# Experts' rows transposed by pairs of 32-row runs, with a new order of the gathers, scatters and weight splits

**Profiler page.** How to read it: one execution, slowest core, us unless ns; L and a number is a source line. 1 busy time by engine, 2 the same in 40 slices (tenths; PEclk the granted TensorE clock), 3 DMA queues, 4 the chain that set the end, 5 groups by cost and what they waited for, 6 DMA issues and landing times.

```text
span 10391.2 us, 164567 instructions
## 1 busy us (share of the span) xinstructions
PE 9303.1 (90%) x44592; PEld 7771.0 (75%) x44593; DVE 6707.5 (65%) x11579; ACT 4619.4 (44%) x7714; POOL 5543.7 (53%) x5081
## 2 busy tenths in 40 slices
PE   7888888888885899988999999999889998899988
PEld 5666666666664788877888787888777887788877
DVE  7888888888884555555555555555555555565554
ACT  6776776776772333333333333333333333333332
POOL 2443443443444556656656665565666656655564
PEclk9999999999997999999999999999999999999999
DMA  1111111111112455454555554555444554554553
GB/s 72 36 40 34 36 40 34 36 40 34 36 36 71 100 111 119 103 104 103 106 105 118 106 107 103 122 106 102 99 103 103 108 112 91 120 108 102 120 105 71
DMA packets 582615, 884.11 MB, mean 85 GB/s; under 512 B 321809, under 2 KB 395537, under 8 KB 582034
## 3 DMA queue, kind: packets, MB, share of 16 engines
q0 software_dynamic: 209920, 604.72, 27.8%
q1 hardware_dynamic: 372242, 274.31, 10.7%
HBM read 1031.23 MB, written 375.92 MB: 135 GB/s over the span
## 4 chain that ended last, share of the span: by engine, by line
PE 47%; issue 7%; DVE 5%; another core or an unknown queue 3%; POOL 3%; DMA 2%; ACT 1%; DVEq 0%; POOLq 0%; ACTq 0%; SPq 0%
PE bank L1490 31%; PE bank L1513 15%; DMA xg<-xn_rows,gather_row 2%; DVE xT L1398 2%; POOL xg L1285 2%; POOL out_rows L1297 1%; DVE gu_lo L1409 1%; DVE xT_lo L1403 1%; DVE h_lo L1426 1%; DVE h L1421 1%; DVE h_hi L1424 0%; DVE rows_out L1433 0%; ACT gu_hi L1334 0%; ACT xT_hi L1327 0%
## 5 line engine op out<-in xcount | busy, mean ns | idle before, releaser
L1285 POOL DMA_INDIRECT xg<-xn_rows,gather_row x2304 | 2744.6, 1191 | 2304.5 <-PE bank L1490 1139.4
L1490 PE MATMUL bank<-xT_hi,gu_hi 128*128 128x512 f32 (+2 forms) x6912 | 2598.1, 376 | 427.3 <-DVE gu_lo L1409 323.0
L1490 PE MATMUL bank<-xT_lo,gu_hi 128*128 128x512 f32 (+2 forms) x6912 | 2585.3, 374 | 0.0
L1490 PE MATMUL bank<-xT_hi,gu_lo 128*128 128x512 f32 (+2 forms) x6912 | 2582.5, 374 | 0.0
L1297 POOL DMA_INDIRECT out_rows<-rows_out,entry_now x576 | 1520.9, 2641 | 591.2 <-DVE rows_out L1433 316.5
L1490 PEld LDWEIGHTS bank<-xT_hi,gu_hi 128*128 128x128 f32 x6912 | 1331.0, 193 | 605.7 <-issue 434.7
L1345 ACT ACTIVATE gated<-bank 128x512 f32<-128x512 f32 x432 | 258.7, 599 | 3382.6 <-PE bank L1490 3060.3
L1490 PEld LDWEIGHTS bank<-xT_lo,gu_hi 128*128 128x128 f32 x6912 | 1331.2, 193 | 162.3
L1490 PEld LDWEIGHTS bank<-xT_hi,gu_lo 128*128 128x128 f32 x6912 | 1329.1, 192 | 162.6
L1513 PE MATMUL bank<-d_hi,h_hi 128*128 128x512 f32 x3162 | 1258.2, 398 | 132.6 <-DVE h_lo L1426 94.7
L1398 DVE STREAM_TRANSPOSE xT<-xg 128x512 f32<-128x512 f32 x1152 | 717.0, 680 | 897.9 <-DMA xg<-xn_rows,gather_row 897.9
(11 more groups left out here) (157 smaller groups left out, 15360.4 us busy)
## 6 DMA issues: line engine op xcount, KB each, us to landing
gu_raw<-in_L_ffn_gate_proj SPq DMA_DIRECT2D x576, 384.0 KB
gu_raw<-in_L_ffn_up_proj SPq DMA_DIRECT2D x576, 384.0 KB
d_raw<-in_L_ffn_down_proj SPq DMA_DIRECT2D x144, 1536.0 KB
xg<-xn_rows,gather_row POOLq DMA_INDIRECT x2304
x_t<-in_x SPq DMA_DIRECT2D x64, 512.0 KB
out_rows<-x SPq DMA_DIRECT2D x64, 512.0 KB, 2.7
xn_rows<-xn SPq DMA_DIRECT2D x64, 512.0 KB
entry_in<-slot_table SPq DMA_DIRECT2D x580, 4.0 KB
```

The source lines that it names most:

```text
L1285: pool.indirect_dma_start(out=xg[:, m, :], out_offset=None, in_=quarter_rows, in_offset=bass.IndirectOffsetOnAxis(ap=gather_row[:, m:m + 1 ...
L1490: last = nc.tensor.matmul(bank[:, 0:cols], w[:, c, n, j * P:(j + 1) * P], v[:, c, 0:cols], start=(c == 0 and w is gu_hi and v is xT_hi), s ...
```

**Old kernel.**

| what | before |
|---|---|
| median of 3 runs | 10411.94 us (10385.25 to 10425.42) |
| the profiled execution's own time | 10392.92 us |
| its span | 10391.2 us |
| mean granted TensorE clock | 0.958 |
| busy share of the span: PE, DVE, ACT, POOL | 90%, 65%, 44%, 53% |
| gather L1285 on POOL | x2304, mean 1191 ns |
| scatter L1297 on POOL | x576, mean 2641 ns |
| transpose L1398 on DVE | x1152, mean 680 ns |
| 5000 to 7000 us: PE busy, DMA share | 1915.37 us, 0.52 |
| 7000 to 9000 us: PE busy, DMA share | 1831.87 us, 0.50 |

**Reference program.**

```python
x = x + attention(layernorm(x), ctx)
x2d = layernorm(x).reshape(T, 1024)                    # T = 8192
weights, experts = top_k(softmax(x2d @ gate_kernel), 8)   # normalised to sum 1
# rows sorted by expert, each expert e with its own rows:
w0 = rows @ gate_proj[e]          # 1024 x 384
w1 = rows @ up_proj[e]            # 1024 x 384
y  = (silu(w0) * w1) @ down_proj[e]   # 384 x 1024
x = x + sum over the 8 of weights * y
```

**Change tried.** Rows are transposed two runs at a time (for all eight column blocks) instead of one column block at a time (for all sixteen runs), and each pair of gathers of the next tile waits only for the transpose of its own pair. The count from TensorE goes. GpSimd issues all 16 gathers of a tile and then 4 scatters, where it had gathers between the scatters. ScalarE and VectorE split the next tile's weights (j = 0, 1) before the third silu and the first output rows, and j = 2 right after them; before, j = 0 came after the second quarter and j = 1, 2 at the start of the next tile. SyncE loads gate and up together ahead of the entries, and waits for the down weights at the end of its tile. In the schedule, an expert's last tiles are the short ones instead of its first; the number of each size is the same.

```diff
-            do(dve.tensor_reduce(mark[:, 1, :], spared[:, :, 1:LESS:2], AX.X, ALU.add))
-            do(dve.tensor_tensor(mark[:, 0, :], halves[:, :], mark[:, 1, :], ALU.subtract))
+            do(dve.tensor_reduce(pairs[:, :], spared[:, :, 1:LESS:2], AX.X, ALU.add))
+            do(dve.tensor_tensor(whole[:, :], tiles[:, :], halves[:, :], ALU.subtract))
+            do(dve.tensor_tensor(mark0[:, 0, :], whole[:, :], pairs[:, :], ALU.add))
+            do(dve.tensor_tensor(mark0[:, 1, :], tiles[:, :], pairs[:, :], ALU.subtract))
+            do(dve.tensor_scalar(mark[:, :, :], mark0[:, :, :], 0.0, None, ALU.max))
...
-            do(dve.tensor_tensor(smaller[:, :, :], index[:, :].unsqueeze(1).to_broadcast([P, 2, SCHED_COLS]),
-                                 tile_mark[:, :, :], ALU.is_lt))
-            do(dve.tensor_tensor(over[:, :, :], index[:, :].unsqueeze(1).to_broadcast([P, 2, SCHED_COLS]),
-                                 tile_mark[:, :, :], ALU.min))
+            do(dve.tensor_tensor(past[:, :, :], index[:, :].unsqueeze(1).to_broadcast([P, 2, SCHED_COLS]),
+                                 tile_mark[:, :, :], ALU.subtract))
+            do(dve.tensor_scalar(smaller[:, :, :], past[:, :, :], 0.0, None, ALU.is_ge))
+            do(dve.tensor_scalar(over[:, :, :], past[:, :, :], 0.0, None, ALU.max))
...
-        PACES = MC * (DC - 1)
-        GATHERS_AT_PACE = (11, 13, 15, 17, 19, 21)
-        GATHERS_BETWEEN = ((0, 9), (9, 11), (11, 13), (13, 15))
-        assert PACES == 21
...
-        gathered, scattered = sem("gathered"), sem("scattered")
+        gathered, scattered = [sem(f"gathered{n}") for n in range(PAIRS)], sem("scattered")
...
 
             def tile(t):
-                entries, expert, rows = scheduled(t, FIRST_ROW, TABLE_PAD), expert_of(t - 1), rows_of(t - 2)
-                load_entries(t, entries)
-                load_gate_or_up(t - 1, 0, expert)
-                load_rows(t - 2, rows)
-                load_gate_or_up(t - 1, 1, expert)
-                load_down(t - 1, expert)
+                load_entries(t)
+                load_gate_up(t - 1)
+                load_rows(t - 2)
+                load_down(t - 1)
+                hold(d_loaded, 16 * t)
...
-            def gather(t, runs):
-
-                if runs[0] == 0:
-                    hold(rows_made, t + 1)
-                    hold(xt_ready, DC * t)
-                for m in runs:
-                    if m < len(GATHERS_AT_PACE):
-                        hold(gu_pace, PACES * (t - 2) + GATHERS_AT_PACE[m])
+            def gather(t):
+
+                hold(rows_made, t + 1)
+                for m in range(RUNS):
+                    pair, second = divmod(m, 2)
+                    if not second:
+                        hold(xt_ready, PAIRS * (t - 1) + pair + 1)
                     pool.indirect_dma_start(
                         out=xg[:, m, :], out_offset=None, in_=quarter_rows,
                         in_offset=bass.IndirectOffsetOnAxis(ap=gather_row[:, m:m + 1], axis=0),
-                        bounds_check=KQ * (T + SLOT_ROWS) - 1, oob_is_err=True).then_inc(gathered, 16)
...
-            def scatter(t, q):
-
-                if q == 0:
-                    hold(entry_kept, 16 * 2 * KQ * (t + 1))
-                    hold(scattered, 16 * Q * t)
-                hold(left_ready, Q * t + q + 1)
-                hold(right_ready, Q * t + q + 1)
-                pool.indirect_dma_start(
-                    out=out, out_offset=bass.IndirectOffsetOnAxis(ap=entry_now[:, q, 0:1], axis=0),
-                    in_=rows_out[:, q, :], in_offset=None, bounds_check=T + SLOT_ROWS - 1, oob_is_err=True,
-                    compute_op=ALU.add).then_inc(scattered, 16)
...
+                        bounds_check=KQ * (T + SLOT_ROWS) - 1, oob_is_err=True).then_inc(gathered[pair], 16)
+
+            def scatter(t):
+
+                hold(entry_kept, 16 * 2 * KQ * (t + 1))
+                hold(scattered, 16 * Q * t)
+                for q in range(Q):
+                    hold(left_ready, Q * t + q + 1)
+                    hold(right_ready, Q * t + q + 1)
+                    pool.indirect_dma_start(
+                        out=out, out_offset=bass.IndirectOffsetOnAxis(ap=entry_now[:, q, 0:1], axis=0),
+                        in_=rows_out[:, q, :], in_offset=None, bounds_check=T + SLOT_ROWS - 1, oob_is_err=True,
+                        compute_op=ALU.add).then_inc(scattered, 16)
...
             def tile(t):
-                for q in range(Q):
-                    gather(t, range(*GATHERS_BETWEEN[q]))
-                    scatter(t - 2, q)
-                gather(t, range(GATHERS_BETWEEN[Q - 1][1], RUNS))
+                gather(t)
+                scatter(t - 2)
...
-            def start_of(t):
-                for j in range(1, MC):
-                    gate_up_hi(t, j)
+            def tile(t):
                 for k in range(MC):
-                    down_hi(t, k)
-                for j in range(MC):
-                    silu(t, j)
-
-            def tile(t):
-                start_of(t - 1)
-                for q in range(Q):
-                    left_rows(t - 1, q)
-                    for c in (2 * q, 2 * q + 1):
-                        x_hi(t, c)
-                    if q == 1:
-                        gate_up_hi(t, 0)
+                    down_hi(t - 1, k)
+                silu(t - 1, 0)
+                silu(t - 1, 1)
+                gate_up_hi(t, 0)
+                gate_up_hi(t, 1)
+                silu(t - 1, 2)
+                left_rows(t - 1, 0)
+                gate_up_hi(t, 2)
+                for c in range(DC):
+                    x_hi(t, c)
+                    if c in ROWS_AFTER:
+                        left_rows(t - 1, 1 + ROWS_AFTER.index(c))
...
-                wait(dve, gathered, 16 * RUNS * t)
+                for pair in range(PAIRS):
+                    wait(dve, gathered[pair], 32 * t)
...
-            def transpose_rows(t, c):
-                if c == 0:
-                    dve.wait_ge(gathered, 16 * RUNS * (t + 1))
+            def transpose_rows(t, pair):
+
+                dve.wait_ge(gathered[pair], 32 * (t + 1))
+                if pair == 0:
                     wait(dve, xt_lo, DC * t)
-                dve.transpose(xT[:, c, :].rearrange("p (m r) -> p m r", r=QUAD), xg[:, :, c * QUAD:(c + 1) * QUAD]
-                              ).then_inc(xt_ready, 1)
+                dve.transpose(xT[:, :, 2 * pair * QUAD:2 * (pair + 1) * QUAD].rearrange("p c (m r) -> p m c r", r=QUAD),
+                              xg[:, 2 * pair:2 * pair + 2, :].rearrange("p m (c r) -> p m c r", r=QUAD)).then_inc(xt_ready, 1)
...
-            def weights_of(t):
-                for j in range(1, MC):
-                    gate_up_lo(t, j)
+            def tile(t):
+                rows_to_gather(t + 1)
+                transpose_rows(t, 0)
+                transpose_rows(t, 1)
                 for k in range(MC):
-                    down_lo(t, k)
-
-            def tile(t):
-                weights_of(t - 1)
+                    down_lo(t - 1, k)
+                transpose_rows(t, 2)
+                transpose_rows(t, 3)
                 hidden(t - 1, 0)
+                transpose_rows(t, 4)
+                transpose_rows(t, 5)
+                hidden(t - 1, 1)
+                transpose_rows(t, 6)
+                transpose_rows(t, 7)
+                gate_up_lo(t, 0)
+                gate_up_lo(t, 1)
+                hidden(t - 1, 2)
+                right_rows(t - 1, 0)
+                gate_up_lo(t, 2)
                 for c in range(DC):
-                    transpose_rows(t, c)
-                    if c == 0:
-                        rows_to_gather(t + 1)
-                hidden(t - 1, 1)
-                hidden(t - 1, 2)
-                for q in range(Q):
-                    right_rows(t - 1, q)
-                    for c in (2 * q, 2 * q + 1):
-                        x_lo(t, c)
-                    if q == 1:
-                        gate_up_lo(t, 0)
+                    x_lo(t, c)
+                    if c in ROWS_AFTER:
+                        right_rows(t - 1, 1 + ROWS_AFTER.index(c))
...
-                        if c % 2 and (n, c) != (1, DC - 1):
-                            last.then_inc(gu_pace, 1)
```

More of the change, by code:

```diff
@@ L994, in schedule_stage @@
         halves = sb(mem, "halves", [P, E], F32)
+        pairs = sb(mem, "pairs", [P, E], F32)
+        whole = sb(mem, "whole", [P, E], F32)
         mark = sb(mem, "mark", [P, 2, E], F32)
+        mark0 = sb(mem, "mark0", [P, 2, E], F32)
         index = sb(mem, "index", [P, SCHED_COLS], F32)
@@ L998, in schedule_stage @@
         tile_mark = sb(mem, "tile_mark", [P, 2, SCHED_COLS], F32)
+        past = sb(mem, "past", [P, 2, SCHED_COLS], F32)
         smaller = sb(mem, "smaller", [P, 2, SCHED_COLS], F32)
@@ L1154, in experts_stage @@
         D_BANK = (banks[6:8], banks[0:2], banks[2:4], banks[6:8])
-        PACES = MC * (DC - 1)
-        GATHERS_AT_PACE = (11, 13, 15, 17, 19, 21)
```

(114 more changed lines are left out.)

**Outcome.** The edit saved 3.9% of the run time.

| what | before | changed |
|---|---|---|
| median | 10403.09 us (10 runs) | 9992.45 us (9 runs) |
| ratio to the kernel before | 1 | 0.9608, 95% interval 0.9591 to 0.9626 |
| span of the profiled execution | 10391.2 us | 9998.6 us |
| mean granted clock | 0.958 | 0.975 |

The account below looks back on a forecast made before the run. TensorE was taken to set the time, standing idle around short tiles with late output rows. Idle time of 323.0 + 85.7 us and 120 of lower clock make 529; three quarters, 400 us, gave 10,010 us, range 9,880 to 10,230.

Parts of the forecast that it names:

- Short tiles with late output rows bound the old kernel, and the change frees them: Experts' stage: TensorE waits 323.0 us for the first gu_lo, half of it at the 48 384-column tiles.
- The output rows waited for the row entries, which had to wait for the scatters: VectorE's first output rows: 48 waits, 370.6 us, put down to entries SyncE loads only after the previous tile's scatters land.
- The splits ahead leave only one split and x_lo between the output rows and TensorE: ScalarE and VectorE lists: gu_lo 0 and 1 move ahead of the output rows, leaving one gu_lo and x_lo between.
- Scatters run together land earlier, and so do the entries: GpSimd: four scatters without gathers between them land the last some 5 us earlier, and so the entries.
- The different order of the short tiles does nothing: Schedule: a different order of short tiles inside an expert leaves their number alone; no gain was counted for it.
- The sum, 529 us at three quarters: 323.0 + 85.7 us idle and 120 of lower clock; three quarters, 400 us, counted because GpSimd needs 36 us per tile.
- The way to slower: Expert's short last tile: new weights must land within 25 us; 48 tiles losing 5 us more give 10,650 us; slower 0.08.
- The clock: TensorE's 144 matmuls after a late start take 35.17 us, not 32.66; 48 times 2.51 = 120 us to be regained.

**Why the time was right and two reasons were not.**

The forecast was 10,010 us against 10,412 before; measured were 9992.45, a ratio of 0.9608 to the old kernel. **The main cause** of the gain: short tiles no longer take as long as full ones. A 384-column tile took 47.5 us in the mean in the old kernel, 49.8 after another short one, though its matmuls need about 37.5; in the changed kernel it takes 42.2. Those 48 tiles give 48 x 5.3 = 253 us of the 393 us between the spans; the 77 full tiles give 95 us (50.6 us each before, 49.4 after) and the 17 of 448 columns 34. **What gave most of it** is that the splits of the next tile's weights no longer stand behind the output rows. The old kernel with only these splits moved ahead of the output rows reached 0.9718, and its 384-column tiles took 42.0 us; the changed kernel with only the splits moved back fell to 0.9956. So the splits ahead are the largest part, 2.8 of the 3.9%. What held a short tile, as the lists and the waits read, was a loop outside TensorE, through transposes, gathers, output rows and scatters, with the weight splits in the same lists: when one wait was taken out of it, another grew. The rest of the change (transposes by pairs, gathers at once and ahead of the scatters) adds 1.4% on top of the splits and the new tile order (0.9750 without it, 0.9608 with it), and nothing without the order (0.9715 against 0.9718). Which of its pieces does that was not separated; holding all gathers back until the transposes were done, with the scatters still behind them, cost 1.6%, mostly in full tiles, and left the short ones at 41.4 us.

- *Short tiles with late output rows bound the old kernel, and the change frees them.* Right, and so was the place: the 323.0 us of waits for the first low part of the weights went to none.
- *The output rows waited for the row entries, which had to wait for the scatters.* Wrong. This is the step that failed. The entries had landed in every tile 5.8 us or more before TensorE ended the right half of the first quarter, and 34 of the 48 waits stood at the second quarter, which does not wait for entries; the prediction took all 48 for the first. The rows waited for TensorE's signal that a down group was done: 251 such signals came late, by 965 us together, while GpSimd issued gathers back to back. With that run broken up in the old kernel, no signal was late and the waits for the low part of the weights fell to 21.8 us. But the kernel became 0.7% slower, since TensorE then waited 469.9 us for h_lo, the low part of the hidden values, behind transposes that waited for later gathers. So these late signals were one form of the loop's wait, not the loss itself.
- *The splits ahead leave only one split and x_lo between the output rows and TensorE.* Right, with 2.8% by itself. Their effect is more than the order: with them alone, one signal was late instead of 251, and a scatter took 1759 ns instead of 2641, as VectorE's weight splits no longer run unbroken for 8 us over it. Signals on time and shorter scatters (1931 ns) came also with the run of gathers broken up in the old kernel, which gained nothing by them; that run paid with later gathers, though, so how the 2.8% divide between order, signals and scatters stays open.
- *Scatters run together land earlier, and so do the entries.* They did, by more than the 5 us that were counted: in short tiles the last scatter ended 33.5 us (median) after the first down group before and 14.7 us after the change. But nothing waited for the entries. Shorter scatters come already with the splits ahead, where gathers still stand between them.
- *The different order of the short tiles does nothing.* Wrong: putting it back in the changed kernel cost 1.1% (0.9715 against 0.9608). Part can be read off: 448-column tiles, 12 of 17 of which followed a short tile in the old order, took 48.9 us with it and 46.6 or 46.3 without. In the old kernel with the splits ahead, the new order gained nothing (0.9750 against 0.9718), as 384-column tiles after short ones grew from 45.5 to 47.1 us. Why was not tried.
- *The sum, 529 us at three quarters.* The total fits, not all of its terms, and that three quarters was the right share is luck: it was taken for GpSimd's load per tile, and what stayed was something else. Of 409 us of idle time, 323 went, but the 85.7 us of waits for h_lo stayed at 75.0. Before, they stood behind transposes that waited for gathers (874.0 us on VectorE; none after). After, part of them goes with the late signals for the second silu, and the 57.5 us that are left when no silu is late stand in an expert's short last tile, before a tile with new weights. The clock gave 87.3 us of busy time where 120 were counted.
- *The way to slower: new weights in a short last tile, with a split ahead of the third silu.* It exists and is small: with the signals on time, the 22 short tiles during which new weights landed still stood 2.6 us each, against none for the other 26.

The Trainium skill, page "SBUF — State Buffer", section "Who interferes with whom", says that VectorE and GpSimd share a port pair as an exclusive lock, also where a VectorE instruction has two SBUF inputs and a GpSimd instruction reads SBUF. It says as well that a probe did not show tensor_tensor stalling a DMA, and infers that descriptor generation needs the write side, which tensor_tensor leaves alone. This case's scatters stretched all the same: 48 of 576 took 8.5 to 10.1 us, one of them 9.97 us under 8 us of tensor_tensor splits with two SBUF inputs, while 122 beside an idle VectorE took 1.62 us in the mean. Where page and measurement differ, the measurement decides; that a shared port is the reason was not tried by a run of its own.

**What to carry to other kernels.**

Where tiles differ in length, compare the time per tile with the work of each size: short tiles that take as long as full ones are held by a loop outside the bounding engine, and the wait that shows there is only the loop's last link, so taking that wait away may move it and gain nothing. Put what the next tile needs and what depends on no output ahead of the output work in every engine's list. Before a wait is put down to one semaphore, look which instruction it stands at and whether the program waits for that semaphore there. Judge the parts of a change in pairs as well as alone: here the order of the tiles was worth 1.1% with the new gathers and nothing with the old ones.

**What the runs showed of the hardware that was not expected.**

TensorE's signals to ScalarE and VectorE can come many microseconds after the matmul that raises them, while GpSimd issues gathers back to back. In the old kernel, of 193 signals of the down products that were raised while their reader stood idle, with five or more gathers issued on end up to then, 174 were late, by 4.3 us in the mean; of 537 with fewer, 4. Most were let through 1.0 to 1.7 us after the end of a gather. In the changed kernel TensorE itself also paused briefly between matmuls (49.8 us in its gate and up products, in waits that the trace calls issue; none with the runs broken up). Waiting for landing after the fourth and the seventh gather in the old kernel, and after the fourth and the eighth in the changed one, removed nearly all of it (no late signal, and 12 by 21 us). The run alone is not enough, though: in the changed kernel so broken up, eight gathers still followed on end, and with the splits ahead in the old kernel, runs of five gathers or more held none of 237 such signals. What else it takes stays open. The Trainium skill, page "VectorE: DVE Perf Modes", section "The TRN2 errata — SBUF-src ops pay a fixed extra latency per instruction", advises spacing dense semaphore increments from several engines, because of a known deadlock on trn2; no run here shows a deadlock, and that the two are related was not tried.
